# DLRM interaction tower: the Gram products of a tile in four fills of 32 samples, half of them as pairs on 64 PSUM partitions

### What is the reference?

```python
e = jnp.stack([tbl_f[ids[:, f]] for f in range(26)], axis=1)       # 512 x 26 x 128
x = jnp.concatenate([bottom[:, None, :], e], axis=1)               # 512 x 27 x 128
gram = jnp.einsum('bfd,bgd->bfg', x, x)[:, triu_i, triu_j]         # 512 x 351
h = jnp.concatenate([gram, bottom], axis=1)                        # 512 x 479
h = jnp.maximum(h @ W_top1 + b_top1, 0.0)                          # 479 x 512
h = jnp.maximum(h @ W_top2 + b_top2, 0.0)                          # 512 x 256
y = h @ W_top3                                                     # 256 x 1
```

### Which lines change?

- A fill is always 32 samples, so 16 fills in place of 9. The first 16 samples of a fill are taken two at a time: one matmul with 64 stationary columns (two slots of 32) and 54 moving ones writes a 64x54 block, of which the two diagonal 27x27 blocks are kept. The other 16 are single products, 8 on lane 2 and 8 on lane 3. One pair, one single on lane 2 and one on lane 3 alternate. A fill has 24 matmuls for 32 samples.
- `feat` has 32 slots for a sample; VectorE sets the 5 unused ones to zero at the start. The broadcast ids have a ring of 3 buffers in place of one for each group.
- VectorE copies the two halves of the paired samples, ScalarE the two single lanes: two copies of 32x216 on each engine for a fill of 32.
- In `plan()` the fills are no longer cut into parts, several stand two in a row, and the layer 2 steps 1, 2 and 3 of tile 1 stand behind the last fill, where only layer 1 of tile 2 and what follows it stood.

```diff
--- before.py
+++ after.py
@@ -86,15 +86,18 @@
 SLOTS = 32
-LANES = P // SLOTS
-FILLS = [(0, 0, 16), (0, 64, 16), (1, 0, 16), (1, 64, 16), (2, 0, 16), (2, 64, 16),
-         (3, 0, 16), (3, 64, 12), (3, 112, 4)]
+PAIRS = 8
+FILL = 4 * PAIRS
+FILLS = [(t, first) for t in range(TILES) for first in range(0, P, FILL)]
 FILLS_TO = [sum(fill[0] < t for fill in FILLS) for t in range(TILES + 1)]
 GRAM_RING = 2
-PART = 2
+IDS_RING = 3
 K_STEPS = 14
@@ -118,11 +121,11 @@
         ids_sb = sb("ids_sb", [P, IDS_AT[TILES]], I32)
         rows_sb = sb("rows_sb", [P, ROWS_RING, PER_BATCH, D])
         ident = sb("ident", [P, P])
-        feat = sb("feat", [P, TILES, P, F])
+        feat = sb("feat", [P, TILES, P, SLOTS])
         raw = sb("raw", [OH_P, 2, MAX_COLS])
         hi = sb("hi", [OH_P, 2, MAX_COLS], F32R)
         lo = sb("lo", [OH_P, 2, MAX_COLS], F32R)
-        ids_bc = sb("ids_bc", [OH_P, IDS_BASE[GROUPS]], I32)
+        ids_bc = sb("ids_bc", [OH_P, IDS_RING, 2 * B], I32)
         row_no = {m: sb(f"row_no_{m}", [OH_P, m]) for m in sorted(set(CHUNKS))}
         one_hot = sb("one_hot", [OH_P, OH_RING, 2 * B], F32R)
         bottom_sb = sb("bottom_sb", [P, B])
@@ -156,6 +159,7 @@
         s_bottom = sem("s_bottom")
         s_row_no = sem("s_row_no")
         s_ident = sem("s_ident")
+        s_pads = sem("s_pads")
         s_hi = sem("s_hi")
         s_lo = sem("s_lo")
         s_one_hot = sem("s_one_hot")
@@ -215,12 +219,21 @@
             n = OH_COLS[g]
             return one_hot[:, (CHUNK_BASE[g] + c) % OH_RING, e * n:(e + tabs) * n]
-        def gram_block(u, j):
-            t, first, n = FILLS[u]
-            src = gram_bank[u % GRAM_RING][j * SLOTS:(j + 1) * SLOTS, 0:n * F]
-            return (src.rearrange("p (n g) -> p g n", g=F),
-                    gram_sb[t * SLOTS:(t + 1) * SLOTS, :, first + n * j:first + n * (j + 1)])
+        def paired_block(u, which):
+            t, first = FILLS[u]
+            src = gram_bank[u % GRAM_RING][which * SLOTS:(which + 1) * SLOTS, 0:2 * PAIRS * F]
+            dst = gram_sb[t * SLOTS:(t + 1) * SLOTS, :, first:first + 2 * PAIRS]
+            return (src.rearrange("p (n s g) -> p s g n", s=2, g=F)[:, which, :, :],
+                    dst.rearrange("p g (n s) -> p s g n", s=2)[:, which, :, :])
+        def single_block(u, lane):
+            t, first = FILLS[u]
+            start = (2 + lane) * SLOTS
+            at = first + (2 + lane) * PAIRS
+            return (gram_bank[u % GRAM_RING][start:start + SLOTS, 0:PAIRS * F].rearrange("p (n g) -> p g n", g=F),
+                    gram_sb[t * SLOTS:(t + 1) * SLOTS, :, at:at + PAIRS])
         def half(h):
@@ -246,8 +259,11 @@
                 if g == 2:
                     sp.wait_ge(s_one_hot_used, DIRECT)
+                if g >= IDS_RING:
+                    sp.wait_ge(s_one_hot, CHUNK_BASE[g - IDS_RING + 1])
                 if g > 0:
-                    sp.dma_start(ids_bc[:, cols], ids_cols[:, cols], max_dma_last_dim=PACKET).then_inc(s_ids_bc[g], 16)
+                    sp.dma_start(ids_bc[:, g % IDS_RING, 0:cols.stop - cols.start], ids_cols[:, cols], max_dma_last_dim=PACKET).then_inc(s_ids_bc[g], 16)
                 m = CHUNKS[g]
                 for h in range(PIECES[g]):
                     for e, f in enumerate(group):
@@ -341,29 +357,35 @@
                     last = pe.transpose(tr_bank[q % 2][:, k * P:(k + 1) * P], rows_sb[:, q % ROWS_RING, k, :], ident[:, :])
                 last.then_inc(s_transposed, 1)
-            def gram(u, part):
-                t, first, n = FILLS[u]
-                if part == 0:
+            def gram(u):
+                t, first = FILLS[u]
+                if u == FILLS_TO[t]:
                     pe.wait_ge(s_batch_in, BATCHES_TO[t + 1])
                     if u == 0:
                         pe.wait_ge(s_lookup, LATE_GROUP)
                         pe.wait_ge(s_bottom_in, 1)
+                        pe.wait_ge(s_pads, 1)
                     if u == FILLS_TO[FROM_TILE[ONE_HOT_GROUPS[LATE_GROUP][0]]]:
                         pe.wait_ge(s_lookup, LATE_GROUP + 1)
                         pe.wait_ge(s_lookup_dve, 1)
-                    if u >= GRAM_RING:
-                        pe.wait_ge(s_gram_act, u - GRAM_RING + 1)
-                        pe.wait_ge(s_gram_dve, u - GRAM_RING + 1)
-                for i in range(part * PART, min(n, (part + 1) * PART)):
-                    for j in range(LANES):
-                        own = feat[:, t, first + n * j + i, :]
-                        last = pe.matmul(gram_bank[u % GRAM_RING][j * SLOTS:j * SLOTS + F, i * F:(i + 1) * F],
-                                         lhsT=own, rhs=own, start=True, stop=True, tile_position=(0, j * SLOTS))
-                if part == gram_parts(u) - 1:
-                    last.then_inc(s_gram, 1)
+                if u >= GRAM_RING:
+                    pe.wait_ge(s_gram_act, u - GRAM_RING + 1)
+                    pe.wait_ge(s_gram_dve, u - GRAM_RING + 1)
+                out = gram_bank[u % GRAM_RING]
+                for i in range(PAIRS):
+                    b = first + 2 * i
+                    pe.matmul(out[0:2 * SLOTS, 2 * i * F:2 * (i + 1) * F],
+                              lhsT=feat[:, t, b:b + 2, :].rearrange("p b f -> p (b f)"), rhs=feat[:, t, b:b + 2, 0:F],
+                              start=True, stop=True, tile_position=(0, 0))
+                    for lane in range(2):
+                        start = (2 + lane) * SLOTS
+                        own = feat[:, t, first + (2 + lane) * PAIRS + i, 0:F]
+                        last = pe.matmul(out[start:start + F, i * F:(i + 1) * F], lhsT=own, rhs=own,
+                                         start=True, stop=True, tile_position=(0, start))
+                last.then_inc(s_gram, 1)
             def bottom_part(t):
@@ -447,12 +469,10 @@
                 src = tr_bank[q % 2][:, 0:len(slots) * P].rearrange("p (f b) -> p f b", b=P)
                 act.activation(dst, src, ACT.Copy).then_inc(s_batch_in, 1)
-            def gram_out(u, part):
-                if part < gram_parts(u) - 1:
-                    return
+            def gram_out(u):
                 act.wait_ge(s_gram, u + 1)
-                for j in (2, 3):
-                    src, dst = gram_block(u, j)
+                for which in range(2):
+                    src, dst = single_block(u, which)
                     last = act.activation(dst, src, ACT.Copy)
                 last.then_inc(s_gram_act, 1)
@@ -475,7 +495,7 @@
             act.dma_start(ids_sb[:, IDS_AT[1]:], ids_rows[:, IDS_AT[1]:]).then_inc(s_ids_rest, 16)
-            act.dma_start(ids_bc[:, 0:IDS_BASE[1]], ids_cols[:, 0:IDS_BASE[1]],
+            act.dma_start(ids_bc[:, 0, :], ids_cols[:, 0:IDS_BASE[1]],
                           max_dma_last_dim=PACKET).then_inc(s_ids_bc[0], 16)
             split_hi(0)
             act.dma_start(bottom_sb[:, :], bottom_t).then_inc(s_bottom, 16)
@@ -506,15 +526,13 @@
                     dve.wait_ge(s_one_hot_used, n - OH_RING + 1)
                 tabs = len(ONE_HOT_GROUPS[g])
-                dve.tensor_scalar(one_hots(g, c, 0, tabs), ids_bc[:, IDS_BASE[g]:IDS_BASE[g + 1]],
+                dve.tensor_scalar(one_hots(g, c, 0, tabs), ids_bc[:, g % IDS_RING, 0:tabs * OH_COLS[g]],
                                   row_no[CHUNKS[g]][:, c:c + 1], None, ALU.is_equal).then_inc(s_one_hot, 1)
-            def gram_out(u, part):
-                if part < gram_parts(u) - 1:
-                    return
+            def gram_out(u):
                 dve.wait_ge(s_gram, u + 1)
-                for j in (0, 1):
-                    src, dst = gram_block(u, j)
+                for which in range(2):
+                    src, dst = paired_block(u, which)
                     last = dve.tensor_copy(dst, src)
                 last.then_inc(s_gram_dve, 1)
@@ -568,6 +586,7 @@
                 if g == LATE_GROUP and c == CHUNKS[g] - 1:
                     late_lookup_out()
+            dve.memset(feat[:, :, :, F:], 0.0).then_inc(s_pads, 1)
             dve.wait_ge(s_row_no, len(row_no))
             for n in range(OH_RING):
                 next_one_hot(n)
@@ -579,16 +598,12 @@
-def gram_parts(u):
-    return -(-FILLS[u][2] // PART)
 def plan():
     def batches(*qs):
         return [("batch", q) for q in qs]
-    def fill(u, first=0, end=None):
-        return [("gram", u, part) for part in range(first, gram_parts(u) if end is None else end)]
+    def fill(*us):
+        return [("gram", u) for u in us]
     def layer_1(t, *chunks):
         return [("layer 1", t, c) for c in chunks or range(Z_CHUNKS)]
@@ -605,14 +620,11 @@
     return (lookup(0, 0, 6) + batches(0) + lookup(0, 6) + lookup(1, 0, 3) + batches(1) + lookup(1, 3) + batches(2)
             + lookup(2, 0, 5) + batches(3) + lookup(2, 5) + lookup(3, 0, 2) + batches(4) + lookup(3, 2, 7) + batches(5)
             + lookup(3, 7) + lookup(4, 0, 4) + batches(6) + lookup(4, 4, 7) + batches(7) + lookup(4, 7)
```

(13 more changed lines are left out.)

### What did one profiled run look like?

The page is one execution under the profiler, slowest core; times in us unless marked ns, Lnnn a source line. Parts: engine busy times, 40 slices in busy tenths (PEclk is TensorE's granted clock), DMA queues, the critical chain, the costliest instruction groups (busy, mean ns, idle before and its releaser), DMA issues.

```text
span 107.5 us, 3341 instructions
## 1 busy us (share of the span) xinstructions
PE 99.2 (92%) x1472; PEld 82.4 (77%) x1472; DVE 66.6 (62%) x104; ACT 54.8 (51%) x68; POOL 60.2 (56%) x66
## 2 busy tenths in 40 slices
PE   4979999999999999999999999999999997984990
PEld 4954888888787887878788998797789865954970
DVE  0069999999999899989976630244434245421022
ACT  3024369778957939952808384438349235200020
POOL 3778777777777787778777777777740000000000
PEclk9999999999999999999999999999999999997599
DMA  1899999996995992159971276328547711731000
GB/s 27 279 354 353 379 287 346 325 348 185 334 343 157 365 329 70 49 106 256 291 235 50 55 117 168 101 58 132 141 132 95 87 30 51 82 82 51 18 0 1
DMA packets 11166, 18.48 MB, mean 172 GB/s; under 512 B 2374, under 2 KB 5366, under 8 KB 11024
## 3 DMA queue, kind: packets, MB, share of 16 engines
q1 hardware_dynamic: 8736, 13.66, 45.5%
q0 software_dynamic: 1856, 3.80, 11.8%
q10 hardware_dynamic: 560, 0.81, 2.3%
HBM read 16.49 MB, written 1.77 MB: 170 GB/s over the span
## 4 chain that ended last, share of the span: by engine, by line
PE 76%; DMA 10%; DVE 6%; ACT 3%; issue 2%; ACTq 0%; DVEq 0%; SPq 0%
PE bank L329 39%; PE bank L363 12%; PE bank L394 8%; PE bank L341 5%; PE bank L409 5%; DMA ids_bc<-ids_cols 5%; PE bank L325 3%; DMA gram_dump<-gram_sb 3%; PE bank L386 3%; DVE one_hot L509 2%; DMA z<-gram_dump 2%; ACT feat L448 2%; DVE lo L497 1%; DVE gram_sb L518 1%; ACT gram_sb L456 1%
## 5 line engine op out<-in xcount | busy, mean ns | idle before, releaser
L304 POOL DMA_INDIRECT rows_sb<-tbl,ids_sb x58 | 59.3, 1022 | 18.6 <-issue 16.5
L509 DVE TENSOR_SCALAR one_hot<-ids_bc,row_no 128x1024 fp32r<-128x1024 int32 (+1 forms) x52 | 36.6, 747 | 7.9 <-DMA ids_bc<-ids_cols 6.1
L329 PE MATMUL bank<-one_hot,hi 128*128 128x512 f32 (+1 forms) x100 | 40.0, 400 | 0.1
L329 PE MATMUL bank<-one_hot,lo 128*128 128x512 f32 (+1 forms) x100 | 38.3, 383 | 0.0
L329 PEld LDWEIGHTS bank<-one_hot,hi 128*128 128x128 f32 x100 | 18.8, 188 | 4.0 <-DVE one_hot L509 0.4
L448 ACT ACTIVATE feat<-bank 128x512 f32<-128x512 f32 (+1 forms) x16 | 18.0, 1140 | 7.0 <-PE bank L341 7.0
L329 PEld LDWEIGHTS bank<-one_hot,lo 128*128 128x128 f32 x100 | 18.8, 188 | 3.5 <-issue 0.2
L518 DVE COPY gram_sb<-bank 32x432 f32<-32x432 f32 (+2 forms) x18 | 9.9, 550 | 14.9 <-PE bank L363 14.7
L433 ACT ACTIVATE hi<-raw 128x1024 fp32r<-128x1024 f32 (+2 forms) x13 | 13.3, 1052 | 9.2 <-DMA raw<-tbl 9.1
L394 PE MATMUL bank<-z,w1p_sb 126*128 126x128 f32 (+1 forms) x96 | 14.2, 305 | 2.1 <-DMA z<-gram_dump 2.1
L363 PEld LDWEIGHTS bank<-feat 128*27 128x27 f32 x1024 | 11.5, 104 | 6.0 <-issue 4.0
(11 more groups left out here) (19 smaller groups left out, 31.9 us busy)
## 6 DMA issues: line engine op xcount, KB each, us to landing
raw<-tbl SPq DMA_DIRECT2D x12, 256.0 KB, 6.2
raw<-tbl SPq DMA_DIRECT2D x8, 320.0 KB, 5.3
ids_bc<-ids_cols SPq DMA_DIRECT2D x4, 512.0 KB, 5.5
gram_dump<-gram_sb SPq DMA_DIRECT2D x8, 216.0 KB, 3.8
raw<-tbl SPq DMA_DIRECT2D x8, 128.0 KB, 4.3
rows_sb<-tbl,ids_sb POOLq DMA_INDIRECT x58, 4.8
w1p_sb<-w_pairs SPq DMA_DIRECT2D x1, 756.0 KB
ids_bc<-ids_cols ACTq DMA_DIRECT2D x1, 512.0 KB, 4.9
```

Source lines behind the costliest of these rows:

```text
L304: pool.indirect_dma_start(out=rows_sb[:, q % ROWS_RING, k, :], out_offset=None, in_=tables[GATHERED[s]][:, :], in_offset=bass.IndirectOffs ...
L329: last = pe.matmul(oh_bank[g % 2][e][:, OH_FROM[g]:], lhsT=part[:, g % 2, col:col + D], rhs=one_hots(g, c, e), start=(c == 0 and part is h ...
L509: dve.tensor_scalar(one_hots(g, c, 0, tabs), ids_bc[:, IDS_BASE[g]:IDS_BASE[g + 1]], row_no[CHUNKS[g]][:, c:c + 1], None, ALU.is_equal).th ...
```

### How fast was the old version?

| | before |
|---|---|
| time, median of 3 (lowest to highest) | 110.9 us (109.59 to 111.24) |
| time of the profiled execution, and its span | 109.6 us, 107.5 us |
| PE busy | 99.2 us, 92% of the span |
| DVE, ACT, POOL busy | 66.6, 54.8, 60.2 us |
| DMA | 18.48 MB, mean 172 GB/s |
| Gram matmuls (L363) | 1024 records, 14.3 us busy, 12% of the chain that ended last |
| copies of the fills, VectorE / ScalarE | 9.9 / 8.7 us |
| mean granted TensorE clock | 0.984 of full speed |

### Did it help?

| | before | after |
|---|---|---|
| time, median of 6 (lowest to highest) | 110.4 us (109.44 to 111.24) | 166.44 us (163.95 to 169.56) |
| span of the profiled execution | 107.5 us | 164.8 us |
| mean granted TensorE clock | 0.984 | 0.824 |

The changed kernel takes 1.50 times as long (95% interval 1.483 to 1.520). A kernel's runs fall into a faster and a slower group, here and in the experiments, and each ratio with its interval compares the faster ones, while each median takes all.

What follows compares the result with a forecast made beforehand. The prediction took TensorE to bound the kernel where the change acts, by its list's length and waits. It summed 110.9 - 3.1 (gains at the end) + 1.3 (dearer Gram fills) = 109.1 us, between 106.3 and 112.6 us.

Steps and rivals of the forecast that it cites:

- A fill costs 0.88 us, 0.08 more than before: Gram matmuls on TensorE: a fill was estimated at 0.88 us against 0.8 on average, costing 16 x 0.08 = 1.3 us.
- The worst case: Gram pairs: without overlap of weight load and product in one lane, 0.14 us a pair, fills add 5.6 us: 113.4 us.
- its 1.09 us for eight layer 1 records: Layer 1 on TensorE: 8 records give 0.272 us per fp32 matmul with 128 moving columns, used to price moving columns.
- The list ends better: End of TensorE's list: shorter waits between last fills and less idling before the last tile's layer 1, gaining some 3.1 us.
- 1.2 us of waits between the last fills: Chain between the last fills: whole fills and early copies should take away most of two waits, 0.78 and 0.46 us.
- 1.9 us in the tail: Before last tile's layer 1: three moved layer 2 step pairs (1.6 us) fill most idle time; VectorE's copies wait less.
- the 0.78 us: The first of two waits in the chain between the last fills, which the new order should mostly remove.
- the 0.46 us: The second of two waits in the chain between the last fills, which the new order should mostly remove.
- Copies, zeroing and the ring of ids lie off the chain: Fill copies double in number and halve in size; they, the zeroing and the ids' ring were claimed off the chain.

### Why was the prediction wrong?

The forecast was 109.1 us, at most 112.6; measured were 166.44 us.

**The main cause.** The change alternates a 64-wide and a 32-wide output tile on TensorE, and each change of width costs 0.125 us. The same 24 products of a fill (32 samples) took 3.38 us with 16 changes, 2.37 us with 8 and 1.62 us with 2. Sixteen fills with 16 changes are 16 x 16 x 0.125 = 32 us, the largest part of the 57.3 us by which the span grew. The Trainium skill has the rule, in "TensorEngine Tiling (Array Packing)", Key Properties: "Changing tiling mode (not just tile) drains the TensorE"; it gives no price. The runs agree, if the two widths count as two modes: with pairs on both halves of the partitions, so that only the position changed with every product, a fill took 1.00 us and the kernel 106.27 us in its one run.

**The second part is the clock.** The granted clock of the changed kernel fell to 0.50, the lower level of 1.2 GHz, in stretches where its records show TensorE busy all the time, and its mean was 0.824. With 8 changes in a fill it stayed at 1.0. Only the order inside a fill differs between the two, so the alternation brings the slow clock as well; by which mechanism was not tried. The runs of the changed kernel go with the clock too: 163.95 us at 0.842, 169.56 us at 0.796. The step from 8 changes to 16 cost 38.1 us of span. Of this 16 x 1.01 = 16 us are the stops at full clock, and the other 22 us go with the slow clock: 48 rounds (a pair and two singles) at 0.62 in place of 0.42 us are 9.5 us, and some 12.5 us are lookups and layers in slow stretches. The busy times bear this out: with 16 changes layer 1 took 15.4 us in place of 12.4, layer 2 11.6 in place of 8.1, the transposes 10.7 in place of 9.0 and the bottom part 6.1 in place of 4.3, 10.0 us in all, and two groups of lookup records, eight and twelve, took 2.86 and 3.68 us in place of 1.60 and 2.32, 2.6 us more.

**The sum of the growth.** Span +57.3 us: 32 us of stops; 9.2 us because the 24 products without them take 1.38 us a fill, 22.1 us in all, against 12.9 us of Gram in the chain before; 22 us of slow clock; less some 6 us saved elsewhere, which is what is left. Two other runs give the same 6 us: with the eight pairs of a fill first and its singles behind them the Gram took 26.0 us, 13.1 more than before, and the span grew by 7.3; with all pairs 16.0 us, 3.1 more, and the span fell by 3.2.

Point by point:

- *A fill costs 0.88 us, 0.08 more than before.* This is the step that failed. It was built from moving columns and the weight load, had no term for a change of width, and took for granted that the pair's lane and the single lanes would overlap as four equal lanes did. It measured 3.38 us at full clock and 8 x 0.62 = 5.0 at half. Of the 2.50 us that were missing at full clock, 2.00 are the 16 changes; the other 0.50 is that the 24 products without them come to 1.38 us, by the line through the three orders. For a fill of one width the estimate was not far off: 1.00 us with all pairs.
- *The worst case is 1.15 us a fill, from load and product not overlapping in a lane.* That would have given 113.4 us, at 0.14 us a pair, a price given without a working. It isn't what made the loss: 8 pairs on one side of the array, with one change of width, took 1.07 us, so 0.94 us or 0.118 us a pair. Whether load and product overlap in one lane stays open: a pair there takes nearly twice the 63 ns of pairs on two sides in turn.
- *A sign of the price stood in the trace before, unread.* The chain of the kernel before shows the same eight records of layer 1's bottom part once behind transposes of the same width and once behind a Gram burst:

```profile
63.95 0.89 PE bank L386 x8
64.84 0.83 PE bank L363 x53
65.67 1.09 PE bank L386 x8
```

  The 0.20 us more go with the change from 32 to 128 wide; the kernel with pairs alone shows the same 0.89 and 1.09 us (from 64 to 128). It was paid once a burst there; the change brought such a step into the innermost loop. The forecast took its 1.09 us for eight layer 1 records from a row behind a Gram burst, so it held this price as if it were product time.
- *The list ends better: 1.2 us of waits between the last fills, 1.9 us in the tail.* Right in direction, and larger. Of the two waits only the 0.78 us is TensorE's; the 0.46 us stands in the chain before a copy of VectorE. With one width and the new order, TensorE idled 0.1 us before layer 1; in the kernel before it was 2.1 us. The chain of the kernel with all pairs:

```profile
90.50 3.41 DMA gram_dump<-gram_sb
...
93.97 2.50 DMA z<-gram_dump
...
96.51 3.17 PE bank L406 x24
99.69 1.86 PE bank L421 x8
```

  A gain that the forecast did not count is the clock. Windows of the kernel before, the wait and the layer 1 behind it:

```profile
95.80:98.30 2.50, 0.45 (x3) 1.00 0.09 26
98.36:102.90 4.54, 4.54 (x25) 0.63 0.09 27
```

  After 2.1 us of idle TensorE the clock was 0.63, and layer 1 of the last tile took 4.54 us; without the wait it took 3.17 us with all pairs and 2.68 us in the changed kernel. So the new order was worth the idle time and 1.4 to 1.9 us of clock as well; no run moved the layer 2 steps alone. The clock part isn't there in every run of the kernel before: in 7 of its 13 later runs the mean clock was 1.0. With the 0.78 us this is 4 to 5 of the 6 us. The other part was not taken apart by a run; fewer bursts, each with its changes of width, would lower the time too.
- *Copies, zeroing and the ring of ids lie off the chain.* Right. With only the pairs taken out the kernel took 109.18 us, ratio 0.998 (0.991 to 1.006) to the kernel before. That its gain at the end did not show in the time goes with TensorE's stops of 0.97, 1.34 and 1.08 us in or behind its long rows of small products. The profile names no releaser for them. That they are a shortage of instructions, 64 products for two fills in place of 32, is a guess; the kernel with 64-wide pairs alone, with half as many products, had no stop of TensorE without a releaser.

### What carries over to other kernels?

Count the changes of output width in TensorE's list, not only products and columns: here each costs 0.125 us between 64 and 32, about as much as a whole pair (0.118 us). An alternation can also bring the slow clock, which then lengthens everything around it. Keep one width for a whole burst, and if two are needed, do all of one and then all of the other. Before pricing a new mix of shapes, look in the profile for a group that stands once behind its own width and once behind another, and take the difference.

### What did the runs show of the hardware?

- The stop at a change of width seems hardly to depend on the clock: if the rest of a round doubles at half clock, as layer 2 did (1.86 to 3.71 us), 0.224 us of a round with two changes is fixed, against 0.25 us from counting changes. This is an estimate from two times, 0.422 and 0.620 us.
- A TensorE whose records show it busy for 100% of a stretch was granted half the clock, for as long as 13 us (109 to 122 us): 3.7 us of layer 2, behind fills with two changes of width for every four samples, and 9.3 us of such fills.
- Two lanes of 64, used in turn, give a 64x54 fp32 product every 63 ns; one lane alone gives one every 118 ns.
